# Attention scores of two heads as four alternating 64-row products each, from stacked high and low tiles, with a maxima row as the fourth and the last block's causal mask applied as a minimum

## The chip, the cores and the metric

The kernel runs on 8 cores of one Trainium2 chip, four for each of the two batch rows. A core has five engines with instruction streams of their own: PE (TensorE, matrix products; weight loads are shown apart as PEld), DVE (VectorE), ACT (ScalarE), POOL (GpSimd) and SP (SyncE, which issues the DMAs here). They meet only through semaphores. The metric is the time of one execution on the device, in microseconds, of the slowest core; lower is better.

## What is computed

```python
xn  = layernorm(x)                       # x is [2, 1024, 128]
out = x + branch(xn) + decoder(xn)
# branch: a gated linear recurrence over the tokens gives Q and K, then softmax attention, 16 heads of 8
# decoder, 4 layers:
h = rms(x, ln1_w); q, k, v = h @ wq, h @ wk, h @ wv       # 16 query heads, 4 key/value heads, of 64
q = q*cos + rot_half(q)*sin;  k = k*cos + rot_half(k)*sin
scores = einsum('bhqd,bhkd->bhqk', q, k) / sqrt(64) + causal_bias
x = clip(x + (softmax(scores) @ v) @ wo, -100, 100)
h = rms(x, ln2_w); top 2 of 8 experts, each silu(h @ wg[e]) * (h @ wu[e]) @ wd[e], FF 256
x = clip(x + moe(h), -100, 100)
```

## The kernel before

**Stages.** A core computes all 1024 tokens of its batch row in the first three decoder layers (`layer_block`, three times), and in the last layer only its own 256 tokens, every fourth (`last_block`). Ahead of them stand the recurrence and the branch's attention (`full_attention_block`), beside which the first layer's queries and keys are already made. Between one layer's attention and the next lie its experts, beside which the next layer's first queries and keys are made.

**A layer's attention** goes over 16 pairs of heads (8 pairs for the first half of the queries, qc=0, then 8 for the second, qc=1), each over tiles of 128 keys: 3 steps a pair in qc=0, 7 in qc=1, so 24 + 56 = 80 steps. In each step s PE makes the transposed scores of both heads (`score(s)`, 128 keys x 512 queries a head, one PSUM bank a head, `pair_bank[0]`, no second buffer), ACT takes their exponentials out of these banks (`exponentials(s)`, line 1018, one instruction a head), POOL masks the diagonal block, DVE and POOL share the additions for the denominators (`add`), and two steps later PE multiplies the probabilities with the values (`mix`, line 1107). PE's order in a step is score(s), units, mix(s-2), units. The "units" are all the rest: `coarse` (line 725, the scores of high parts alone in the other orientation, from which DVE takes each query's maximum, lines 517 and 519), `maxima`, `denominators`, `query`, `key`, `value`, `output` and `norm`. A table that is built ahead (`UNITS_AT`) sets after which step each stands, and every engine goes through it in the same order. In the diagonal's second pair of key tiles one "double" step does two tiles of 256 queries.

**Precision.** The products are of fp32r operands, so q and k are each split: `high` (ACT) casts the rotated 128x512 tile, whose upper 64 rows are one head and lower 64 the other, and `low` (DVE) subtracts the cast from it. In `q1`/`k1` there is a tile for each head: for keys, high part in the head's own rows and low part in the other 64; for queries, high part in both halves of the rows. One 128-row product k1 x q1 gives hi*hi + lo*hi. The tile pair `k2`/`q2` holds the high key and low query in one half, and in the other a row of ones (keys) against a row of minus the maxima (queries), which two DMAs a pair write (`shift_rows`, SP, from `maxrow`); k2 x q2 gives hi*lo and the shift. So there are two products a head and step:

```python
for i in range(2):
    if s:
        pe.wait_ge(m.s_probs, 2 * s - 1 + i)       # this head's exponential of step s-1
    for x, (stationary, moving) in enumerate(((m.k1, m.q1), (m.k2, m.q2))):
```

**Last block.** 4 groups of 2x2 heads with 8 key tiles give 32 steps. There the causal mask is a third product between the two (line 1645, identity x `own_mask_r`, 0 or -1e9), and the additions wait for the exponentials alone.

Of the kernel before, what the change touches and what calls it, by code (L numbers as in the profile page):

```python
# [8 lines left out]
F32 = mybir.dt.float32  # L9
# [34 lines left out]
FAR = -1e9  # L44

# [354 lines left out]
def shift_rows(sp, m, plan, h):  # L400
# [6 lines left out]
    for i in range(2):  # L407
        row = HEAD_ROWS[1 - i].start
        sp.dma_start(m.q2[slot][i][row:row + 1, :].rearrange("o (q c) -> o q c", c=P).bitcast(F32),
                     m.maxrow[h % 2][4 * i:4 * i + 4, :].bitcast(F32)).then_inc(m.s_shift[slot], 16)  # L410
# [53 lines left out]
def high(act, m, plan, r):  # L464
# [8 lines left out]
    for i, rows in enumerate(HEAD_ROWS):  # L473
        part = m.rotated[r % ROPES][rows, :]
        if kind == "key":
            gp = plan.ropes[r][2]
            act.copy(m.k2[k_slot(x)][gp][i][rows, :], part)
            copy = act.copy(m.k1[k_slot(x)][gp][i][rows, :], part)
        else:
            copy = act.copy(m.q1[q_slot(x)][i][rows, :], part)  # L480
    copy.then_inc(m.s_high, 1)


def low(dve, m, plan, r):

    kind, x = plan.ropes[r][0:2]
    dve.wait_ge(m.s_high, r + 1)
    for i, rows in enumerate(HEAD_ROWS):
        part, other = m.rotated[r % ROPES][rows, :], HEAD_ROWS[1 - i]
        if kind == "key":  # L490

            k1 = m.k1[k_slot(x)][plan.ropes[r][2]][i]
            last = dve.tensor_tensor(k1[other, :], part, k1[rows, :].bitcast(F32), ALU.subtract)  # L493
        else:

            q1, q2 = m.q1[q_slot(x)][i], m.q2[q_slot(x)][i]
# [193 lines left out]
def tensor_unit(pe, m, plan, n):  # L690
# [23 lines left out]
    elif kind == "coarse":  # L714
# [7 lines left out]
        for i, rows in enumerate(HEAD_ROWS):  # L722
            if before[i] is not None:
                released(pe, m, plan, *before[i])
            mm = pe.matmul(m.bank[plan.banks[n][i]][:, 0:keys], m.q1[q_slot(h)][i][rows, qb * P:(qb + 1) * P],  # L725
                           m.k1[k_slot(kh)][gp][i][rows, 0:keys], start=True, stop=True)
# [45 lines left out]
def layer_block(nc, m, d, layer):  # L772
# [9 lines left out]
    with nc.Block() as block:  # L782
# [283 lines left out]
        def _(pe):  # L1066
            def score(s):
# [3 lines left out]
                if kt == 0:  # L1071
# [4 lines left out]
                    if plan.shifts_until(h):  # L1076
                        pe.wait_ge(m.s_shift[q_slot(h)], 2 * 16 * plan.shifts_until(h))
                kh = k_slot(kh)
                blocks = [(kt, HALF // 2, 0), (kt + 1, HALF // 2, HALF // 2)] if is_double(s) else [(kt, first_query(s), first_query(s))]
                for i in range(2):  # L1080
                    if s:

                        pe.wait_ge(m.s_probs, 2 * s - 1 + i)

                    for x, (stationary, moving) in enumerate(((m.k1, m.q1), (m.k2, m.q2))):
                        for t, q0, column in blocks:
                            mm = pe.matmul(scores[:, i * HALF + column:i * HALF + column + HALF - q0], stationary[kh][gp][i][:, t % HT * P:(t % HT + 1) * P],  # L1087
                                           moving[slot][i][:, q0:HALF], start=(x == 0 and t == kt), stop=(x == 1), skip_group_check=True)
                    mm.then_inc(m.s_scores, 1)
# [172 lines left out]
def last_block(nc, m, d, out):  # L1262
# [12 lines left out]
    with nc.Block() as block:  # L1275
        @block.sync
        def _(sp):
# [3 lines left out]
            for unit in plan.units:  # L1281
# [8 lines left out]
                elif unit[0] == "maxima":  # L1290
                    g = unit[1]
                    sp.wait_ge(m.s_maxrow, g + 1)
                    for i in range(2):
                        row = HEAD_ROWS[1 - i].start
                        sp.dma_start(m.q2[g][i][row:row + 1, :].rearrange("o (q c) -> o q c", c=P).bitcast(F32),
# [11 lines left out]
        def _(dve):  # L1307
# [21 lines left out]

            def add(s):  # L1330
                g, kt = divmod(s, TT)
                q0 = kt * OWN_ROWS
                dve.wait_ge(m.s_probs, 2 * (s + 1))
# [90 lines left out]
        def _(pool):  # L1424
            def add(s):
                g, kt = divmod(s, TT)
                q0 = kt * OWN_ROWS
                pool.wait_ge(m.s_probs, 2 * (s + 1))
# [27 lines left out]
            pool.tensor_copy(m.own_mask_r[:, :], m.own_mask[:, :]).then_inc(m.s_set, 1)  # L1456
# [1085 lines left out]
```

## Time and profile before

| | |
|---|---|
| time before, median of 3 runs | 1513.37 us (1511.24 to 1519.15) |
| profiled execution, span of its slowest core (core 2) | 1512.5 us |
| spans of the eight cores | 1492.4 to 1512.5 us |
| PE busy | 1291.6 us |
| DVE busy | 1050.0 us |
| ACT and POOL busy | 717.3 and 715.9 us |
| mean granted clock of core 2's TensorE | 0.917 |

The profile is of one execution of its own, and this page gives no time for it beside the span of its slowest core, which lies 0.9 us below the median of the runs. "Busy" counts instructions from start to end; PE's overlap in the pipeline, so that a busy PE is not at its peak. The granted clock is a share of full speed: 1.0 is 2.4 GHz, 0.5 is 1.2 GHz.

### The profile page before, as it was taken

How to read it: one execution, taken by the hardware profiler on the slowest of the kernel's cores; microseconds unless marked ns; L12 is line 12 of the kernel's file. 1: busy time of each engine (PE TensorE's matmuls, PEld its weight loads, DVE VectorE, ACT ScalarE, POOL GpSimd, SP SyncE). 2: the span in 40 equal slices, each digit the busy share in tenths (PEclk: the TensorE clock that was granted, in tenths of full speed). 3: DMA queues.
4: the chain of work that ended last, by engine and by line, in shares of the span. 5: the costliest groups of instructions: out<-in, count | busy, mean ns of one | idle time of the engine just before them, and what ended most of it. 6: DMA issues, size and time to landing. Idle time of an engine off the chain costs nothing. (4 is left out here: it accounts for less than half of the span.)

```text
span 1512.5 us, 20857 instructions; the slowest of 8 cores (1492.4 to 1512.5 us)
## 1 busy us (share of the span) xinstructions
PE 1291.6 (85%) x6542; PEld 766.2 (51%) x6542; DVE 1050.0 (69%) x2172; ACT 717.3 (47%) x1252; POOL 715.9 (47%) x750
## 2 busy tenths in 40 slices
PE   4757688998998887889999998787998999976996
PEld 2423344453446764435344577544453446863556
DVE  4954668779964666685998445878779974647844
ACT  3338555546554343554554443455545543325442
POOL 0005157466674351565566633447466664414541
PEclk9978698999999998889999999898999999986898
DMA  4002030000000222100000012130000000213001
GB/s 119 1 0 61 8 84 22 8 22 8 15 22 28 67 74 70 29 8 15 15 15 8 22 53 69 48 82 25 8 22 8 15 22 22 73 53 98 15 1 46
DMA packets 56924, 52.24 MB, mean 35 GB/s; under 512 B 10960, under 2 KB 45936, under 8 KB 56816
## 3 DMA queue, kind: packets, MB, share of 16 engines
q1 hardware_dynamic: 56816, 50.91, 12.4%
q8 instruction: 54, 0.88, 0.3%
q14 instruction: 54, 0.44, 0.1%
HBM read 32.58 MB, written 0.13 MB: 22 GB/s over the span
## 5 line engine op out<-in xcount | busy, mean ns | idle before, releaser
L1087 PE MATMUL banks<-q,k 128*128 128x512 f32 (+2 forms) x1152 | 297.0, 388 | 18.4 <-ACT probs L1018 11.3
L1018 ACT ACTIVATE probs<-banks 128x512 f32<-128x512 f32 (+1 forms) x384 | 199.0, 568 | 153.0 <-PE banks L1087 151.0
L1087 PEld LDWEIGHTS banks<-q,k 128*128 128x128 f32 x1152 | 184.4, 194 | 131.8 <-issue 70.3
L820 DVE TENSOR_TENSOR prob_sum<-prob_sum,probs 128x384 f32<-128x384 f32 (+1 forms) x192 | 196.3, 1022 | 51.5 <-POOL probs L934 39.5
L946 POOL TENSOR_TENSOR prob_sum<-prob_sum,probs 128x384 f32<-128x384 f32 (+1 forms) x192 | 221.2, 1152 | 5.1 <-POOL prob_sum L946 4.4
L1107 PE MATMUL banks<-probs,values 128*64 128x512 f32 (+3 forms) x960 | 192.3, 498 | 0.0
L725 PE MATMUL banks<-k,q 64*128 64x512 f32 (+3 forms) x576 | 141.5, 453 | 47.1 <-DVE maxima L519 29.8
L517 DVE TENSOR_REDUCE earlier<-banks 128x1 f32<-128x512 f32 x192 | 123.2, 683 | 55.8 <-PE banks L725 55.3
L953 POOL TENSOR_TENSOR mixed<-mixed,recip 128x512 f32<-128x512 f32 x48 | 64.6, 1346 | 187.9 <-ACT recip L622 187.9
L725 PEld LDWEIGHTS banks<-k,q 64*128 64x128 f32 x576 | 61.7, 193 | 163.7 <-issue 99.1
L934 POOL TENSOR_SCALAR_AFFINE_SELECT probs<-probs 128x256 f32<-128x256 f32 x168 | 88.5, 539 | 96.7 <-ACT probs L1018 96.4
L864 DVE TENSOR_TENSOR probs<-banks,prob_sum 128x1024 f32<-128x1024 f32 x48 | 58.7, 1223 | 90.0 <-ACT prob_sum L1042 66.4
L519 DVE CUSTOM_DVE_ANT_0 unused<-banks,causal 128x128 bf16<-128x128 f32 (+1 forms) x192 | 86.3, 487 | 48.0 <-PE banks L725 45.5
L461 POOL TENSOR_TENSOR rotated<-rotated,swapped 128x512 f32<-128x512 f32 x68 | 97.7, 1436 | 34.7 <-DVE rotated L451 30.1
L458 POOL TENSOR_TENSOR swapped<-swapped,sin 128x512 f32<-128x512 f32 x64 | 89.0, 1391 | 48.0 <-DMA swapped<-raw 48.0
L519 DVE CUSTOM_DVE_ANT_0 unused<-banks,causal,earlier 128x128 bf16<-128x128 f32 (+1 forms) x192 | 97.6, 545 | 19.4 <-PE banks L725 17.3
L1160 PE MATMUL banks<-wd,probs 128*128 128x128 f32 x768 | 100.2, 286 | 8.9 <-DVE x L872 8.9
L1042 ACT ACTIVATE prob_sum<-banks 128x1024 f32<-128x1024 f32 x48 | 49.3, 1027 | 120.6 <-PE banks L1127 120.5
L1160 PEld LDWEIGHTS banks<-wd,probs 128*128 128x128 f32 x768 | 97.1, 201 | 17.6 <-issue 15.2
L1127 PE MATMUL banks<-h_hi,k 128*128 128x512 f32 x264 | 96.1, 418 | 0.4 <-POOL k L966 0.4
L498 DVE TENSOR_TENSOR q<-rotated,q 64x512 fp32r<-64x512 f32 x104 | 82.3, 791 | 1.4
L480 ACT CAST q<-rotated 64x512 fp32r<-64x512 f32 x104 | 64.1, 616 | 36.6 <-POOL rotated L461 35.1
(260 smaller groups left out, 2227.9 us busy)
## 6 DMA issues: line engine op xcount, KB each, us to landing
swapped<-raw SPq DMA_DIRECT2D x272, 64.0 KB, 2.0
wgu<-in_wg_dram SPq DMA_DIRECT2D x56, 128.0 KB, 2.1
wgu<-in_wu_dram SPq DMA_DIRECT2D x56, 128.0 KB, 2.3
wd<-in_wd_dram SPq DMA_DIRECT2D x56, 128.0 KB, 2.3
wq<-in_wq_pairs_dram SPq DMA_DIRECT2D x4, 512.0 KB, 3.6
wo<-in_wo_pairs_dram SPq DMA_DIRECT2D x4, 512.0 KB, 3.9
q<-maxrow SPq DMA_DIRECT2D x104, 2.0 KB
mixed<-in_x_dram SPq DMA_DIRECT2D x1, 512.0 KB, 4.3
```

The lines of the kernel that those rows point to most:

```text
L458: pool.tensor_tensor(to, to, rope_tables(m, plan.ropes[r])[1], ALU.mult).then_inc(m.s_sin, 1)
L461: pool.tensor_tensor(m.rotated[r % ROPES][:, :], m.rotated[r % ROPES][:, :], to, ALU.add).then_inc(m.s_rotated, 1)
L517: dve.reduce_max(m.earlier[:, i, qb:qb + 1], bank[:, 0:HALF], AX.X).then_inc(m.s_max, 1)
L519: dve.tensor_tensor_reduce(out=m.unused[i][:, 0:keys], in0=bank[:, 0:keys], in1=m.causal[:, HALF - keys:HALF], scale=1.0, scalar=m.earlier ...
L725: mm = pe.matmul(m.bank[plan.banks[n][i]][:, 0:keys], m.q1[q_slot(h)][i][rows, qb * P:(qb + 1) * P], m.k1[k_slot(kh)][gp][i][rows, 0:keys] ...
L820: dve.tensor_tensor(to, to, m.probs[s % PROBS][:, 0, column:column + HALF - q0], ALU.add).then_inc(m.s_add_v, 1)
L946: pool.tensor_tensor(to, to, m.probs[s % PROBS][:, 1, column:column + HALF - q0], ALU.add).then_inc(m.s_add_p, 1)
L1018: act.activation(to[:, i, q0:HALF], scores[:, i * HALF + q0:(i + 1) * HALF], ACT.Exp, scale=1.0 / math.sqrt(HD)).then_inc(m.s_probs, 1)
L1087: mm = pe.matmul(scores[:, i * HALF + column:i * HALF + column + HALF - q0], stationary[kh][gp][i][:, t % HT * P:(t % HT + 1) * P], moving ...
L1107: mm = pe.matmul(heads[i * HD:(i + 1) * HD, q0:HALF], m.values[k_slot(kh)][:, (kt + x) % 4, g * HD:(g + 1) * HD], probs[:, i, column:colum ...
L1127: mm = pe.matmul(bank[:, f * HALF:(f + 1) * HALF], weight[slot][:, cols], h[b][:, :], start=(x == 0), stop=(x == len(terms) - 1))
L1160: mm = pe.matmul(m.down_bank[:, tt * C:(tt + 1) * C], m.act_in[i % 2][:, f * HALF + tt * P:f * HALF + (tt + 1) * P], m.wd[:, i % WRING, f, ...
```

## The change

Each rotated tile is now kept whole: `qh`, `ql`, `kh`, `kl` are 128x512 tiles with one head in rows 0 to 63 and the other in rows 64 to 127. `high` becomes one cast and `low` one subtraction of the whole tile. The maxima row moves to a tile of its own (`shift_row`, zero elsewhere), against a constant tile `one`. The scores of a head are four products of 64 rows, the two heads in turn; the step waits once, for both exponentials of the step before; the wait for the maxima row moves from the head of the pair's first step to just ahead of the fourth product. In the last block the mask product goes, and a new DVE instruction (`mask(s)`) takes the minimum of the diagonal columns' exponentials with 3e38 or 0; `add` on DVE and POOL and `mix` on PE wait for it.

```diff
-    for i, rows in enumerate(HEAD_ROWS):                       # high
-        part = m.rotated[r % ROPES][rows, :]
-        if kind == "key":
-            act.copy(m.k2[k_slot(x)][gp][i][rows, :], part)
-            copy = act.copy(m.k1[k_slot(x)][gp][i][rows, :], part)
-        else:
-            copy = act.copy(m.q1[q_slot(x)][i][rows, :], part)
-    copy.then_inc(m.s_high, 1)
+    act.copy(to[:, :], m.rotated[r % ROPES][:, :]).then_inc(m.s_high, 1)
...
-    for i, rows in enumerate(HEAD_ROWS):                       # low
-        if kind == "key":
-            last = dve.tensor_tensor(k1[other, :], part, k1[rows, :].bitcast(F32), ALU.subtract)
-        else:
-            dve.tensor_copy(q1[other, :], q1[rows, :].bitcast(F32))
-            last = dve.tensor_tensor(q2[rows, :], part, q1[rows, :].bitcast(F32), ALU.subtract)
-    last.then_inc(m.s_low, 1)
+    dve.tensor_tensor(lo[:, :], m.rotated[r % ROPES][:, :], hi[:, :].bitcast(F32), ALU.subtract).then_inc(m.s_low, 1)
...
-                for i in range(2):                             # layer_block, score
-                    if s:
-                        pe.wait_ge(m.s_probs, 2 * s - 1 + i)
-                    for x, (stationary, moving) in enumerate(((m.k1, m.q1), (m.k2, m.q2))):
-                        for t, q0, column in blocks:
-                            mm = pe.matmul(...)
-                    mm.then_inc(m.s_scores, 1)
+                if s:
+                    pe.wait_ge(m.s_probs, 2 * s)
+                terms = ((m.kh[kh][gp], m.qh[slot]), (m.kl[kh][gp], m.qh[slot]), (m.kh[kh][gp], m.ql[slot]), (m.one, m.shift_row[slot]))
+                for x, (stationary, moving) in enumerate(terms):
+                    if x == 3 and kt == 0 and plan.shifts_until(h):
+                        pe.wait_ge(m.s_shift[slot], 2 * 16 * plan.shifts_until(h))
+                    for t, q0, column in blocks:
+                        keys = slice(0, P) if x == 3 else slice(t % HT * P, (t % HT + 1) * P)
+                        for i, rows in enumerate(HEAD_ROWS):
+                            mm = pe.matmul(scores[:, i * HALF + column:i * HALF + column + HALF - q0], stationary[rows, keys],
+                                           moving[rows, q0:HALF], start=(x == 0 and t == kt), stop=(x == 3), skip_group_check=True)
+                            if x == 3 and t == blocks[-1][0]:
+                                mm.then_inc(m.s_scores, 1)
...
+            def mask(s):                                       # last_block, DVE
+                g, kt = divmod(s, TT)
+                dve.wait_ge(m.s_probs, 2 * (s + 1))
+                v = m.probs[s % PROBS] if kt else m.prob_sum[g % 3]
+                part = v[:, :, :].rearrange("p i (j q) -> p (i j) q", j=2)[:, :, kt * OWN_ROWS:(kt + 1) * OWN_ROWS]
+                dve.tensor_tensor(part, part, m.own_mask[:, :].unsqueeze(1).broadcast_to([P, 4, OWN_ROWS]), ALU.min).then_inc(m.s_masked, 1)
...
             for s in range(steps + ADD_LAG):                   # last_block, DVE
+                if 0 < s <= steps:
+                    mask(s - 1)
                 if s >= ADD_LAG and (s - ADD_LAG) % TT:
                     add(s - ADD_LAG)
...
-                    pe.matmul(to[:, :, q0:q0 + OWN_ROWS], m.ident_r[:, :], m.own_mask_r[:, :].unsqueeze(1).broadcast_to([P, 2, OWN_ROWS]),
-                              start=False, stop=False, skip_group_check=True)
```

In the last block `score` takes the same form as above, `add` and `mix` wait on `s_masked`, and the two copies that made `own_mask_r` and `ident_r` on POOL go. In the branch's attention POOL sets 5 tiles to zero and 2 rows to one, where it set 16 half tiles and 8 rows. The DMAs are the same ones in the same order.

PE, in the queries' second half of a layer, one step with its units. Before, with `q_2` and `k_0` the tiles of one pair (their last digit the head):

```order
L1087 MATMUL banks<-q_20,k_000 128x512 [waits probs]
L1087 MATMUL banks<-q_20,k_000 128x512
L1087 MATMUL banks<-q_21,k_001 128x512 [waits probs]
L1087 MATMUL banks<-q_21,k_001 128x512
L758 MATMUL banks<-prob_sum,ones 64x512 [waits add_p,masked,add_v,max]
```

After:

```order
L1080 MATMUL banks<-qh,kh 128x512 [waits probs]
L1080 MATMUL banks<-qh,kh 128x512
L1080 MATMUL banks<-qh,kl 128x512 x2
L1080 MATMUL banks<-ql,kh 128x512 x2
L1080 MATMUL banks<-shift_row,one 128x512 x2
L749 MATMUL banks<-prob_sum,ones 64x512 [waits add_p,masked,add_v,max]
```

Four products with a wait at each head have become eight with one wait ahead of all; what follows on PE is unchanged.

DVE, in a layer, where the low part of a new query stands between two instructions of the maxima. Before:

```order
L517 TENSOR_REDUCE earlier<-banks 128x1 [waits unit]
L517 TENSOR_REDUCE earlier<-banks 128x1
L497 CAST q_00<-q_00 64x512 [waits high]
L498 TENSOR_TENSOR q_00<-rotated,q_00 64x512
L497 CAST q_01<-q_01 64x512
L498 TENSOR_TENSOR q_01<-rotated,q_01 64x512
L519 ISA unused,maxima<-banks,causal,earlier 128x512 [waits max,unit]
```

After:

```order
L508 TENSOR_REDUCE earlier<-banks 128x1 [waits unit]
L508 TENSOR_REDUCE earlier<-banks 128x1
L490 TENSOR_TENSOR ql<-rotated,qh 128x512 [waits high]
L510 ISA unused,maxima<-banks,causal,earlier 128x512 [waits max,unit]
```

Four instructions ahead of the maxima have become one.

DVE, in the last block, after the cosines of a query. Before:

```order
L451 TENSOR_TENSOR rotated<-raw,mixed 128x512 [waits low,raw]
L1339 TENSOR_TENSOR prob_sum<-prob_sum,probs 128x2x192 [waits add_v,pv,probs]
L1339 TENSOR_TENSOR prob_sum<-prob_sum,probs 128x2x160 [waits add_v,pv,probs]
```

After:

```order
L452 TENSOR_TENSOR rotated<-raw,mixed 128x512 [waits low,raw]
L1330 TENSOR_TENSOR probs<-probs,own_mask 128x4x32 [waits probs]
L1341 TENSOR_TENSOR prob_sum<-prob_sum,probs 128x2x192 [waits add_v,pv,masked]
L1330 TENSOR_TENSOR probs<-probs,own_mask 128x4x32 [waits probs]
L1341 TENSOR_TENSOR prob_sum<-prob_sum,probs 128x2x160 [waits add_v,pv,masked]
```

A minimum of the step before stands ahead of each addition, and the addition waits for the masks.

## Rows read from the trace of the kernel before

**Rows 1.** The page, part 1: busy time, share of span, instructions.

```profile
PE 1291.6 (85%) x6542; PEld 766.2 (51%) x6542; DVE 1050.0 (69%) x2172; ACT 717.3 (47%) x1252; POOL 715.9 (47%) x750
```

**Rows 2.** By stage: length; PE, PEld, DVE, ACT, POOL busy; clock, DMA share, GB/s.

```profile
192.00:288.00 96.00, 84.22 (x400) 44.12 (x401) 72.74 (x180) 54.12 (x104) 57.90 (x66) 0.89 0.17 45
288.00:463.00 175.00, 166.65 (x829) 85.17 (x829) 139.54 (x268) 90.14 (x172) 109.19 (x104) 0.99 0.06 15
463.00:587.00 124.00, 101.31 (x542) 81.04 (x538) 74.14 (x171) 47.77 (x63) 46.92 (x46) 0.93 0.18 51
...
1402.00:1472.00 70.00, 64.95 (x358) 38.76 (x355) 47.85 (x88) 31.15 (x78) 37.20 (x41) 0.90 0.03 8
```

**Rows 3.** Waits of PE over the span: us in total, times, longest us.

```profile
PE banks L725 <- DVE maxima L519: 29.8, 18, 3.5
...
PE banks L768 <- DVE maxima L519: 14.2, 11, 4.2
...
PE banks L1087 <- ACT probs L1018: 11.3, 9, 1.6
```

**Rows 4.** Groups by form: busy us, mean ns, idle before and what ended it.

```profile
L498 DVE TENSOR_TENSOR q<-rotated,q 64x512 fp32r<-64x512 f32 x104 | 82.3, 791 | 1.4
L480 ACT CAST q<-rotated 64x512 fp32r<-64x512 f32 x104 | 64.1, 616 | 36.6 <-POOL rotated L461 35.1
...
L451 DVE TENSOR_TENSOR rotated<-raw,cos 128x512 f32<-128x512 f32 x64 | 58.8, 925 | 16.3 <-ACT raw L607 15.6
...
L497 DVE CAST q<-q 64x512 fp32r<-64x512 f32 x104 | 53.7, 516 | 8.3 <-ACT q L480 6.2
...
L493 DVE TENSOR_TENSOR k<-rotated,k 64x512 fp32r<-64x512 f32 x32 | 31.6, 987 | 6.0 <-ACT k L478 5.3
...
L477 ACT CAST k<-rotated 64x512 fp32r<-64x512 f32 x32 | 19.7, 616 | 15.9 <-POOL rotated L461 15.6
```

**Rows 5.** DVE's busy time in line 498 from 192 to 288.

```profile
192.00:288.00 96.00, 11.41 (x12) 0.89 0.17 45
```

**Rows 6.** Timeline of DVE from 655.4, of PE at 660.7 (start, duration).

```profile
656.19 1.40 DVE L498 TENSOR_TENSOR q<-rotated,q 64x512 fp32r<-64x512 f32 x1
```
```profile
660.75 0.47 PE L725 MATMUL banks<-k,q 64*128 64x128 f32 x1 [3.54 <-DVE maxima L519]
```

**Rows 7.** Timeline of PE: pitch, one pair of 64-row products, units before scores.

```profile
571.07 0.39 PE L1127 MATMUL banks<-h_lo,k 128*128 128x512 f32 x1
571.30 0.39 PE L1127 MATMUL banks<-h_hi,k 128*128 128x512 f32 x1
```
```profile
833.70 0.49 PE L725 MATMUL banks<-k,q 64*128 64x512 f32 x2
```
```profile
668.28 0.62 PE L725 MATMUL banks<-k,q 64*128 64x256 f32 x4
668.83 0.97 PE L1087 MATMUL banks<-q,k 128*128 128x384 f32 x4
```
```profile
663.05 0.38 PE L768 MATMUL banks<-ident,maxima 128*8 128x128 f32 x1
663.08 0.77 PE L1087 MATMUL banks<-q,k 128*128 128x512 f32 x1
```

**Rows 8.** Timeline of two steps without units: PE, then ACT.

```profile
845.07 1.19 PE L1087 MATMUL banks<-q,k 128*128 128x512 f32 x4
...
846.99 1.19 PE L1087 MATMUL banks<-q,k 128*128 128x512 f32 x4
```
```profile
845.90 1.08 ACT L1018 ACTIVATE prob_sum<-banks 128x512 f32<-128x512 f32 x2 [1.03 <-PE banks L1087]
```

**Rows 9.** Last block, groups by form: the mask product, the smallest additions.

```profile
L1645 PE MATMUL banks<-own_mask_r,ident_r 128*128 128x64 f32 x64 | 14.6, 228 | 0.0
```
```profile
L1339 DVE TENSOR_TENSOR prob_sum<-prob_sum,probs 128x128 f32<-128x128 f32 x4 | 2.8, 710 | 0.7 <-ACT probs L1510 0.4
...
L1339 DVE TENSOR_TENSOR prob_sum<-prob_sum,probs 128x64 f32<-128x64 f32 x4 | 1.1, 269 | 0.9 <-ACT probs L1510 0.7
```

More of the change, by code:

```diff
@@ L724, in tensor_unit @@
                 released(pe, m, plan, *before[i])
-            mm = pe.matmul(m.bank[plan.banks[n][i]][:, 0:keys], m.q1[q_slot(h)][i][rows, qb * P:(qb + 1) * P],
-                           m.k1[k_slot(kh)][gp][i][rows, 0:keys], start=True, stop=True)
+            mm = pe.matmul(m.bank[plan.banks[n][i]][:, 0:keys], m.qh[q_slot(h)][rows, qb * P:(qb + 1) * P],
+                           m.kh[k_slot(kh)][gp][rows, 0:keys], start=True, stop=True)
         mm.then_inc(m.s_unit, 1)
@@ L1632, in score @@
                     pe.wait_ge(m.s_low, max(plan.rope_count(u) for u in (("own_query", g), ("key", 0, gp), ("key", 1, gp))))
-                    pe.wait_ge(m.s_shift[g], 2 * 16)
-                if s == 0:
-                    pe.wait_ge(m.s_set, 2)
-                for i in range(2):
-                    if s:
-                        pe.wait_ge(m.s_probs, 2 * s - 1 + i)
-                    to = by_head(scores[:, i * HALF:(i + 1) * HALF])
-                    keys = slice(kt % HT * P, (kt % HT + 1) * P)
-                    pe.matmul(to[:, :, q0:], m.k1[kh][gp][i][:, keys], by_head(m.q1[g][i][:, :])[:, :, q0:], start=True, stop=False,
-                              skip_group_check=True)
-                    pe.matmul(to[:, :, q0:q0 + OWN_ROWS], m.ident_r[:, :], m.own_mask_r[:, :].unsqueeze(1).broadcast_to([P, 2, OWN_ROWS]),
-                              start=False, stop=False, skip_group_check=True)
-                    mm = pe.matmul(to[:, :, q0:], m.k2[kh][gp][i][:, keys], by_head(m.q2[g][i][:, :])[:, :, q0:], start=False, stop=True,
-                                   skip_group_check=True)
-                    mm.then_inc(m.s_scores, 1)
+                if s:
+                    pe.wait_ge(m.s_probs, 2 * s)
+                keys = slice(kt % HT * P, (kt % HT + 1) * P)
+                terms = ((m.kh[kh][gp], m.qh[g]), (m.kl[kh][gp], m.qh[g]), (m.kh[kh][gp], m.ql[g]), (m.one, m.shift_row[g]))
+                for x, (stationary, moving) in enumerate(terms):
+                    if x == 3 and kt == 0:
+                        pe.wait_ge(m.s_shift[g], 2 * 16)
+                    for i, rows in enumerate(HEAD_ROWS):
+                        mm = pe.matmul(by_head(scores[:, i * HALF:(i + 1) * HALF])[:, :, q0:], stationary[rows, slice(0, P) if x == 3 else keys],
+                                       by_head(moving[rows, :])[:, :, q0:], start=(x == 0), stop=(x == 3), skip_group_check=True)
+                        if x == 3:
+                            mm.then_inc(m.s_scores, 1)
             def mix(s):
@@ L1736, in lasting_tensors @@
     m.given = m.mixed_room[:, 4 * HALF:6 * HALF].rearrange("p (t c) -> p t c", c=C)
-def keys(m, name):
-    return [[[m.sb(f"{name}_{kh}{gp}{i}", [P, HALF], F32R) for i in range(2)] for gp in range(NKV // 2)] for kh in range(K_RING)]
 def queries(m, name):
-    return [[m.sb(f"{name}_{slot}{i}", [P, HALF], F32R) for i in range(2)] for slot in range(Q_RING)]
+    return [m.sb(f"{name}_{slot}", [P, HALF], F32R) for slot in range(Q_RING)]
 def decoder_tensors(m):
     m.values = [m.sb(f"values{i}", [P, 4, NKV * HD]) for i in range(K_RING)]
-    m.k1 = keys(m, "k1")
+    m.kh, m.kl = [], []
+    for kh in range(K_RING):
+        for part, name in ((m.kh, "kh"), (m.kl, "kl")):
+            part.append([m.sb(f"{name}_{kh}{gp}", [P, HALF], F32R) for gp in range(NKV // 2)])
     m.raw = [m.sb(f"raw{i}", [P, HALF]) for i in range(ROPES)]
@@ L1788, in decoder_tensors @@
     m.wq, m.wk, m.wv = m.sb("wq", [C, NH // 2, P]), m.sb("wk", [C, NKV // 2, P]), m.sb("wv", [C, NKV * HD])
-    m.q1 = queries(m, "q1")
+    m.qh, m.ql, m.shift_row = queries(m, "qh"), queries(m, "ql"), queries(m, "shift_row")
+    m.one = m.sb("one", [P, P], F32R)
 def branch_weights(m):
@@ L2500, in own_arrays @@
         "own_causal": np.where(seen, 0.0, FAR).astype(np.float32),
-        "own_mask": np.where(np.arange(P)[:, None] <= rows, 0.0, FAR).astype(np.float32),
+        "own_mask": np.where(np.arange(P)[:, None] <= rows, BOUND, 0.0).astype(np.float32),
         "own_pick": (np.arange(P)[:, None] == rows).astype(np.float32),
```

61 lines of the change are left out of this document (26 added, 35 removed).

## The prediction, as recorded before the run

> **What bounds the kernel now.** I read busy time by engine first: PE is at 1291.6 us of 1512.5, DVE at 1050.0, ACT at 717.3 and POOL at 715.9 [rows 1]. PE is the engine to follow, but the share is an average, so busy time by stage comes next [rows 2]. In the second half of a layer's attention (288 to 463) PE is busy 166.65 of 175 us: 8.4 us are idle, and only less PE work shortens it much. In the first half (192 to 288) it is busy 84.22 of 96, idle 11.8, at a granted clock of 0.89; here DVE with 72.74 us holds it up. Beside the experts (463 to 587) PE is idle 22.7 of 124. The stages come three times. PE's waits say for what: for DVE's maxima 29.8 us ahead of the coarse units and 14.2 ahead of the maxima's own transposes; for the exponentials only 11.3 ahead of the scores [rows 3]. So the maxima lie late on DVE, and the timeline shows why: ahead of one lie the four instructions of a query's low part, one of 1.40 us, and PE stands 3.54 us behind them [rows 6]. The profiled execution's slowest core took 1512.5 us, 0.9 below the median; the sum is made on 1512.5 and carried to 1513.4. About 0.5% (7.6 us) is what a measurement tells from no change.
>
> **Low and high parts.** The low parts cost DVE 82.3 + 53.7 + 31.6 = 167.6 us in 240 instructions of 64 rows [rows 4]. 68 of 128 rows take their place (104/2 queries, 32/2 keys). The nearest row is L451, also two inputs of 128x512, at 925 ns [rows 4]: 68 x 0.92 = 63, so some 105 us of DVE go. The bounds: as dear as L493's 987 ns gives 67; as cheap as the half-tile mean of 791 ns gives 54. ACT's casts are 64.1 + twice 19.7 (L478, the second key cast, is like L477) = 103.5 us; 68 of 0.6 leave 41, 62 go [rows 4]. What the path gets is read by stage. First half: the twelve subtractions of queries take 11.41 us there, 0.95 each and dearer than their mean [rows 5]; with twelve casts and two key parts at their means, 6.2 and 2.0 [rows 4], low parts are 19.6. Seven of 0.85 make 6, so some 14 go from a DVE that stands ahead of PE. PE was idle 11.8, of which not all is DVE's; I give back 10.5. The second half has as many low parts, but PE's idle 8.4 limits it; 5 come back. Beside the experts (two keys, four queries) it is 4 of the idle 22.7, since silu and the weights' parts share in that wait. The first block has the same six and a rest that ACT and POOL set: 2, and POOL's memsets lie under that work.
>
> **Scores on PE.** A 128-row product of 512 columns follows its like by 0.23 us [rows 7]. Two 64-row products on different row halves together take 0.49 [rows 7]; four 128-row products take 1.19, and 1.19 - 3 x 0.23 = 0.50, so a pair costs what one cost [rows 7, 8]. Four pairs are then 0.92 as before. What changes is the neighbourhood. Four coarse products (2 of 256 and 2 of 512 columns) are followed by the scores after 0.55 us [rows 7], where their columns take 0.12 + 0.23 = 0.35: 0.20 is the cost of going from 64-row to 128-row products. After a 128-row unit the scores start 0.03 later [rows 7]. The new scores share the coarse form, so 0.2 falls away where coarse units touch scores, 28 times before them and 46 after in a layer's 80 steps, and comes on where 128-row units do, 18 and 14 times: net 42 x 0.2 = 8.4 us a layer, if PE bounds every such place. I take 2.5 in the first half and 6 in the second. If the 0.20 were half of that at most places, because the new pairs' own loads show, 4 a layer would be left; with both halves bound by PE everywhere it is the 8.4.
>
> **The wait.** Both heads now wait for both exponentials, and the heads' last products end together. A step with nothing beside it is then 1.19 to the scores' end, 0.10 to start ACT, 1.08 for two exponentials, 0.05 back: 2.42 to 2.45. Today such a step is 846.99 - 845.07 = 1.92 [rows 8]: 0.5 dearer. But most steps carry a coarse unit or more and take 2.3 to 3.0 or longer for PE's own work, and there the wait is covered; behind the waiting scores stand the mixes and units, and DVE's maxima wait for these. I count about 8 to 10 bare steps a layer, nearly all in the second half: +4. If the cover were gone in all 56 steps, 0.2 to 0.5 each make 11 to 28 a layer. Moving the shift wait behind six products hides up to 1 us where the row lands late, rarely: nothing.
>
> **Last block.** The mask product shows 14.6 us for 64, 0.23 each [rows 9], most of it tail beside the next product; between its columns (64 of 512, 0.03) and all of 0.23 I take 0.12, so 64 x 0.12 = 7.7 (2 to 14.6) leave PE, busy 64.95 of 70 [rows 2]. The minimum is unknown: 128 elements a row, between 269 ns (64-column addition) and 710 (128-column) [rows 9]; I take 0.4, since a form of 4x32 is nearest to the 128 columns without the contention. 32 make 13 on DVE (8.6 to 23), busy 47.85 of 70, less 8 from low parts. It stands one step before mix needs it. Gain 3. At its start the key casts on ACT halve and more, and the shift wait overlaps products: 4.
>
> **Sum.** Per layer: first half -10.5 - 2.5 = -13; second half -5 - 6 + 4 = -7; experts -4 (next to another layer's attention twice). So -39 - 21 - 8, first block -2, last block -4 - 3: -77. 1513.4 - 77 = **1436**. The terms' bounds: the returned idle could be 60% of this or half as much again (the clock of 0.89 rises if PE stands less), so 1395 to 1470 for this case.
>
> **Rivals.** *Mostly absorbed* (0.13): another thing is late next. POOL's additions and ropes are long (57.90 of 96 in the first half [rows 2]) and the serial loop of scores and exponentials bites in 22 steps a layer rather than 9. Half of the low and high parts' 56 us stays away (28), and 13 steps x 0.5 x 3 layers are 20 more: -77 + 28 + 20 = -29, **1485**. Against it: PE waits 44 us for maxima and 11 for exponentials [rows 3]. *Weight loads show* (0.09): a pair's load of keys for its next product can't hide behind the products of its own row half, at 0.10 of the 0.20 above, three times a step and seven in a double one: 64 x 0.3 + 16 x 0.7 = 30 a layer, 91, and 10 in the last block, in steps bound by PE. -77 + 100 is +23; with idle as cover **1510**, and this is the no-change case. Against it: the four coarse products at 668.28 take 0.62 [rows 7], which is their columns' 0.35 and the tail of 1.19 - 4 x 0.23 = 0.27 [rows 8], with nothing over for a second load.
> The Trainium skill has a rule that speaks for this rival: a weight load overlaps products in flight only when its row group differs from theirs ("TensorE: Matmul & The Clock Gate", What overlaps and what doesn't). Each head's next load finds its own half in flight, so read strictly the sum would be this rival's 1510, and by the trace's row, which doesn't agree, the forecast's 1436.
> *Serial loop heavy* (0.05), slower: in `exponentials` the rest of ACT's queue (casts, copies of 0.6) now falls inside every step's round. It decides when more than 0.5 us a step comes on in the 56 steps of the second half, 3 x 56 x 0.6 = 100 against the 77: **1535**. *The halves don't overlap in the score groups* (0.04), slower: 4 x 0.23 more a step, 240 steps, about +220 with part under idle: **1630**. Against it is the coarse pair of 0.49, the same form. The change not doing what it says has no room: the instructions are gone from the order.
>
> **How the numbers follow.** Forecast 0.66, absorbed 0.13, weight loads 0.09, loop 0.05, halves 0.04, and 0.03 for better than 1395. The range 1390 to 1495 takes in the forecast's and the absorbed case, and leaves out the last three and the tail, 2 in 10. Faster by over 0.5%: 0.66 + 0.13 + 0.03 + a third of the weight-load case = 0.85. Within 0.5%: 0.05. Slower: 0.10.
>
> **What the changed profile would show.** Low parts: 68 DVE instructions of 0.7 to 1.0 us, PE's waits for maxima halved or better from 44 us, PE idle in the first half under 5 us. Scores: 8 products in 1.19 us, 0.23 from pair to pair; if pairs stand 0.33 apart, the weight-load case holds; if each of 8 stands 0.23 from the next, the halves don't overlap. After coarse units, scores within 0.03. Bare steps of 2.4 to 2.45 us and PE's waits for exponentials up from 11.3 to 20 to 40 us; over 80 would be the loop. Wrong altogether if DVE's busy time falls by 100 us and the stages keep their lengths.

## The result and the profile after

The changed kernel takes 1444.24 us (median of 4 runs), the kernel before beside it 1512.3; the ratio is 0.9534, with a 95% interval of 0.9501 to 0.9568. Forecast were 1436 and a gain of 77 us; 68 came, inside the range. The profiled span of the slowest core is 1444.2 us against 1512.5. In some executions, whatever the kernel, one die gets a lower clock and the time is longer, and where such runs are among those of an experiment (e5, e7, e9, e10, e11), the times of its other runs are given in place of the median.

Busy time, part 1 of the page, to be held against [rows 1]:

```profile
PE 1250.8 (87%) x7758; PEld 750.9 (52%) x7758; DVE 951.1 (66%) x2032; ACT 650.2 (45%) x1152; POOL 701.1 (49%) x731
```

DVE lost 99 us (forecast 105) and ACT 67 (62). The low and high parts by form, after (busy us, mean ns, idle before):

```profile
L490 DVE TENSOR_TENSOR ql<-rotated,qh 128x512 fp32r<-128x512 f32 x52 | 45.5, 879 | 2.0 <-ACT qh L478 1.8
...
L478 ACT CAST qh<-rotated 128x512 fp32r<-128x512 f32 x52 | 32.1, 620 | 47.3 <-POOL rotated L462 47.1
...
L1330 DVE TENSOR_TENSOR probs<-probs,own_mask 128x128 f32<-128x128 f32 x28 | 18.5, 661 | 4.7 <-ACT probs L1512 4.7
...
L490 DVE TENSOR_TENSOR kl<-rotated,kh 128x512 fp32r<-128x512 f32 x16 | 13.1, 820 | 4.6 <-ACT kh L478 4.5
```

These are 59 us of low parts where [rows 4] had 168. The last block's minimum (line 1330) took 661 ns, where 400 was assumed. PE's waits, against [rows 3]:

```profile
PE banks L1080 <- ACT probs L1009: 22.7, 52, 1.3
...
PE banks L716 <- DVE maxima L510: 17.4, 10, 3.4
...
PE banks L749 <- POOL prob_sum L937: 8.8, 5, 2.0
```

The waits for maxima went from 29.8 + 14.2 us to 17.4, and those for the exponentials doubled. PE is idle 7.3 us in the first half below (84.80 - 77.50), where under 5 were expected. By stage, on core 1 (length; PE, PEld, DVE, ACT, POOL busy; clock, DMA share, GB/s), against [rows 2], whose boundaries lie up to 2 us off these:

```profile
186.30:271.10 84.80, 77.50 (x530) 41.22 (x529) 59.75 (x163) 46.53 (x94) 56.33 (x66) 0.96 0.18 48
271.10:444.30 173.20, 162.55 (x1081) 85.06 (x1082) 127.61 (x245) 84.33 (x163) 107.63 (x104) 0.99 0.06 15
444.30:558.20 113.90, 100.66 (x548) 81.16 (x544) 66.09 (x159) 42.43 (x54) 47.45 (x46) 0.91 0.21 57
```

In the second half PE is busy 4 us less, but the stage is only 1.8 us shorter: idle has come back. Cores differ by a few us a stage through their clock, so the stages are compared in one table, from the profiled executions. A stage begins with its first exponential; second halves and the last block's steps end with their last one. Each number is the median over the eight cores, summed over the three layers (two for the experts). The experiments stand in it too, and the changed kernel profiled a second time (e12), which shows what the same kernel's stages differ by: 3 us ahead of the last block, 1.4 in the second halves.

| | up to layer 0 | first halves | second halves | experts | to last block | its steps | end |
|---|---|---|---|---|---|---|---|
| before | 194.2 | 285.8 | 525.6 | 249.0 | 133.2 | 69.4 | 42.1 |
| after | 186.3 | 259.1 | 522.3 | 227.1 | 131.5 | 67.5 | 44.5 |
| after, again (e12) | 187.1 | 258.2 | 520.9 | 227.4 | 128.5 | 67.5 | 44.5 |
| forecast of the difference | -2 | -39 | -21 | -8 | -4 | -3 | 0 |
| measured (after - before) | -7.9 | -26.7 | -3.3 | -21.9 | -1.7 | -1.9 | +2.4 |
| e3, low parts back | 190.3 | 280.7 | 531.7 | 240.9 | 132.0 | 76.0 | 44.6 |
| e4, low and high parts back | 194.3 | 285.3 | 540.8 | 246.0 | 134.4 | 74.4 | 44.0 |
| e6, 128-row scores, one wait | 184.6 | 258.9 | 510.2 | 227.1 | 130.1 | 67.5 | 44.4 |
| e9, the same, heads alternating | 185.6 | 260.0 | 516.9 | 227.7 | 129.3 | 67.6 | 44.6 |
| e1, a wait for each head | 186.1 | 260.5 | 517.2 | 227.6 | 129.6 | 68.9 | 44.6 |

The total was near, its parts were not: the experts gave nearly three times what was forecast, the second halves a sixth.

Part of this is TensorE's clock. The median core of the kernel before had 1.2 GHz for 223 us of its execution, that of the changed kernel for 150: in the experts 34 and 13, in the first halves 62 and 28.

For the second halves two steps without units show why. PE of the changed kernel, then ACT (start, duration, idle before); [rows 8] are the same steps before:

```profile
421.42 0.50 PE L1080 MATMUL banks<-qh,kh 64*128 64x512 f32 x2 [0.34 <-ACT probs L1009]
421.73 0.42 PE L1080 MATMUL banks<-qh,kl 64*128 64x512 f32 x2
421.96 0.42 PE L1080 MATMUL banks<-ql,kh 64*128 64x512 f32 x2
422.19 0.41 PE L1080 MATMUL banks<-shift_row,one 64*128 64x512 f32 x2
...
423.82 0.51 PE L1080 MATMUL banks<-qh,kh 64*128 64x512 f32 x2 [0.42 <-ACT prob_sum L1009]
...
426.28 0.50 PE L1080 MATMUL banks<-qh,kh 64*128 64x512 f32 x2 [0.45 <-ACT probs L1009]
```
```profile
422.68 1.09 ACT L1009 ACTIVATE prob_sum<-banks 128x512 f32<-128x512 f32 x2 [1.41 <-PE banks L1080]
425.14 1.08 ACT L1009 ACTIVATE probs<-banks 128x512 f32<-128x512 f32 x2 [1.37 <-PE banks L1080]
```

Behind the first pair of a group (0.31 and 0.35 us; the 128-row form has the same, 0.33 in e6 below) the pairs follow each other by 0.23 us, so the halves overlap and no weight load shows. But a step takes 426.28 - 423.82 = 2.46 us against 1.92: the first exponential starts only when all four pairs are through, then PE waits for both. In the second half 17 of a layer's 56 steps now take 2.43 to 2.50 us (median over cores and layers).

### The profile page after: what moved, and what is told of

It is laid out like the page before. It is cut to its first block and busy times, and to the rows that moved or that the text cites. A ratio compares the mean times of both kernels' runs of the same rounds, so it can differ in the third digit from the quotient of the medians.

```text
span 1444.2 us, 23023 instructions; the slowest of 8 cores (1428.2 to 1444.2 us)
## 1 busy us (share of the span) xinstructions
PE 1250.8 (87%) x7758; PEld 750.9 (52%) x7758; DVE 951.1 (66%) x2032; ACT 650.2 (45%) x1152; POOL 701.1 (49%) x731
## 5 line engine op out<-in xcount | busy, mean ns | idle before, releaser
L811 DVE TENSOR_TENSOR prob_sum<-prob_sum,probs 128x384 f32<-128x384 f32 (+1 forms) x192 | 193.7, 1009 | 62.7 <-POOL probs L925 42.1
L508 DVE TENSOR_REDUCE earlier<-banks 128x1 f32<-128x512 f32 x192 | 123.2, 683 | 67.6 <-PE banks L716 67.5
L716 PE MATMUL banks<-kh,qh 64*128 64x512 f32 (+3 forms) x576 | 125.7, 402 | 23.8 <-DVE maxima L510 17.4
L1080 PE MATMUL banks<-qh,kh 64*128 64x512 f32 (+2 forms) x576 | 115.9, 417 | 33.8 <-ACT probs L1009 22.7
L1080 PEld LDWEIGHTS banks<-qh,kh 64*128 64x128 f32 x576 | 55.0, 190 | 134.3 <-issue 58.2
L716 PEld LDWEIGHTS banks<-kh,qh 64*128 64x128 f32 x576 | 62.8, 194 | 99.9 <-issue 64.3
L1154 PE MATMUL banks<-wd,probs 128*128 128x128 f32 x768 | 96.9, 280 | 8.9 <-DVE x L863 8.9
L1154 PEld LDWEIGHTS banks<-wd,probs 128*128 128x128 f32 x768 | 94.1, 195 | 17.8 <-issue 15.3
L1080 PE MATMUL banks<-shift_row,one 64*128 64x512 f32 (+2 forms) x576 | 98.6, 355 | 0.0
L1080 PE MATMUL banks<-ql,kh 64*128 64x512 f32 (+2 forms) x576 | 97.9, 353 | 0.0
L1080 PE MATMUL banks<-qh,kl 64*128 64x512 f32 (+2 forms) x576 | 97.7, 353 | 0.0
```

The source lines that it names most:

```text
L508: dve.reduce_max(m.earlier[:, i, qb:qb + 1], bank[:, 0:HALF], AX.X).then_inc(m.s_max, 1)
L716: mm = pe.matmul(m.bank[plan.banks[n][i]][:, 0:keys], m.qh[q_slot(h)][rows, qb * P:(qb + 1) * P], m.kh[k_slot(kh)][gp][rows, 0:keys], star ...
L811: dve.tensor_tensor(to, to, m.probs[s % PROBS][:, 0, column:column + HALF - q0], ALU.add).then_inc(m.s_add_v, 1)
L1154: mm = pe.matmul(m.down_bank[:, tt * C:(tt + 1) * C], m.act_in[i % 2][:, f * HALF + tt * P:f * HALF + (tt + 1) * P], m.wd[:, i % WRING, f, ...
```

## The experiments

Theory 1: the serial loop of scores and exponentials has swallowed what PE saved. Theory 2, formed after the first eight: it does so because both heads end together. The rival to both: PE's own products, with the changes between 64-row and 128-row ones, set the steps. What DVE and ACT won is tried apart from that.

**e1 and e2: is the loop of scores and exponentials the bound?**

```diff
-                if s:
-                    pe.wait_ge(m.s_probs, 2 * s)
...
                         for i, rows in enumerate(HEAD_ROWS):
+                            if s and x == 0 and t == kt:
+                                pe.wait_ge(m.s_probs, 2 * s - 1 + i)
```

> The changed kernel with one edit: the first product of each head waits for its own exponential alone (head 0's for exponential 2s-1, head 1's for 2s), in the layers and in the last block; order and number of products stay. Theory 1 (the serial loop of scores and exponentials at 2.45 us a step bounds the second half of the queries, so that PE's savings there don't reach the end): head 0's first product now runs beside the second exponential, head 0 ends one slot of 0.23 us ahead of head 1, and a bare or single-coarse step falls from 2.45 to about 2.2 to 2.3; some 30 such steps in each of three layers and 10 in the last block at 0.12 to 0.2 give 12 to 20 us, so about 1426 to 1432. Rival (PE's own products bound these steps): no step shorter by more than 0.05, 1440 to 1446.

Measured: 1440.08 us, ratio 0.9543 (0.9518 to 0.9568), the changed kernel's own within the interval. The total is in the rival's range and not in theory 1's, but the steps did get shorter, which the rival excluded: the mechanism holds, its size doesn't. PE of e1, the same steps:

```profile
421.47 0.81 PE L1079 MATMUL banks<-qh,kh 64*128 64x512 f32 x2
...
423.70 0.78 PE L1079 MATMUL banks<-qh,kh 64*128 64x512 f32 x2
...
425.91 0.81 PE L1079 MATMUL banks<-qh,kh 64*128 64x512 f32 x2
```

A step is 2.21 us, but only the second halves gain, from 522.3 (520.9 in e12) to 517.2. In steps with more units the time is the same with either wait (a step with one coarse unit of 128 keys and a query takes 3.02 us in both), and a step with one coarse unit of 512 keys went from 2.45 only to 2.38.

e2 puts two of head 0's products ahead of head 1's first.

```diff
+                ahead = 2
+                order = sorted((n + (ahead if i else 0), i, n) for i in range(2) for n in range(len(each)))
```

> The changed kernel, but in the layers head 0's first two products stand ahead of head 1's first (then the two alternate, and head 1's last two stand alone), each head waiting for its own exponential alone. Where PE waits for exponentials this hides two slots of 0.23 us: a bare step 2.0 us. Where PE is the bound it adds two slots (0.46) to each step. Theory 1 expects the bare and single-coarse steps at 2.0 to 2.3, but the steps with two units and with denominators 0.3 to 0.46 longer: over a layer's 80 steps some 35 gain 0.2 to 0.45 and 35 lose 0.3 to 0.46, so 1435 to 1460. Rival (PE bounds nearly all): all lose, 1513 or above (240 x 0.46 = 110 us more than 1444, some of it in idle).

1442.01 us, ratio 0.9545 (0.9524 to 0.9566), inside theory 1's range and far below the rival's. Neither the gain of bare steps nor the 0.46 us for PE-bound ones shows in the sum. That the latter is missing is explained by e7.

**e3, e4 and e11: the low and high parts put back.**

```diff
+    for rows in HEAD_ROWS:                                     # low, e3 and e4
+        if kind != "key":
+            dve.tensor_copy(m.spare[q_slot(x)][rows, :], hi[rows, :].bitcast(F32))
+        last = dve.tensor_tensor(lo[rows, :], m.rotated[r % ROPES][rows, :], hi[rows, :].bitcast(F32), ALU.subtract)
...
+    for rows in HEAD_ROWS:                                     # high, e4 and e11
+        if kind == "key":
+            act.copy(m.spare_a[k_slot(x)][plan.ropes[r][2]][rows, :], m.rotated[r % ROPES][rows, :])
+        copy = act.copy(to[rows, :], m.rotated[r % ROPES][rows, :])
```

> The changed kernel with the low parts on DVE again as many instructions as before: two subtractions of 64 rows, and for a query two copies of 64 rows ahead of them, which go to a tile that nothing reads. ACT's cast stays one, the scores stay as changed. If the low parts on DVE carry most of the gain, 50 of the 68 us come back: about 1490, with the stages beside the experts 8 to 10 us longer each and PE's waits for maxima again at 40 us. If the scores' form or ACT's casts carry it, under 15 come back: 1445 to 1460.

> As the kernel before this one, and ACT's casts too as many as before: two of 64 rows for a query, four for a key (two to a tile that nothing reads). What is left of the change is the scores' form, the merged wait and the last block's minimum. If my sum had the parts right, the scores' form is worth 25 (2.5 + 6 a layer) less 12 for the wait, and 3 in the last block: 1495 to 1500. If the loop floor swallows it, 1508 to 1520. The length of the first block tells whether the 8 us won there are the low and high parts' (it is then 70 us again) or POOL's fewer memsets' (it stays at 62).

> The changed kernel with ACT's casts alone as many as before (two of 64 rows for a query, four for a key); the low part stays one subtraction. With the low parts back too, the casts cost 32 us more (from e3 to e4); with the low parts short there is more cover on the way from cast to maxima. If the two add up, 1475; if the casts cost only because DVE was late as well, 1450 to 1460.

e3: 1500.13 us, ratio 0.9934 (0.9916 to 0.9952): 56 us of the 68 are back. e4: 1533.06 us, ratio 1.0146 (1.0109 to 1.0184), slower than the kernel before. Both cases that were expected, up to 1520, are missed. So the low and high parts together are worth 89 us, and what is left of the change (scores, merged wait, last block) costs 22 beside the old parts. Nearly all of these 22 stand in the second halves (540.8 against 525.6), the last block's steps (+5) and the end. The first stretch is 194.3 again, so the 8 us won there are the low and high parts', not the memsets'. With the low parts back, the last block's steps are longer than before (76.0 in e3 and 74.4 in e4, against 69.4), though the mask product is gone; no run parts the minimum from the scores' form there. PE's waits in e4:

```profile
PE banks L1088 <- ACT probs L1017: 32.6, 54, 2.6
PE banks L724 <- DVE maxima L518: 25.8, 14, 3.8
...
PE banks L724 <- ACT recip L619: 11.8, 9, 2.6
PE banks L724 <- ACT qh L481: 11.2, 7, 2.3
...
PE banks L767 <- DVE maxima L518: 10.1, 9, 3.5
```

The casts stand in ACT's queue between exponentials, so, as I read these waits, a longer cast delays both the maxima and the next step.

The 89 us are not idle time alone. e4 and the changed kernel have the same 7758 products, but in e4 PE is busy longer with them: 1272.3 us against 1236.7 by the median core, with 243 us at 1.2 GHz against 150. Part 1 of e4's page, to be held against the changed kernel's above, then the first experts' stretch on e4's slowest core and on core 2 of the changed kernel (the last three numbers: clock, DMA share, GB/s):

```profile
PE 1275.7 (83%) x7758; PEld 759.2 (50%) x7758; DVE 1056.5 (69%) x2204; ACT 715.0 (47%) x1252; POOL 704.9 (46%) x731
```
```profile
470.10:593.60 123.50, 101.27 (x548) 81.15 (x544) 73.63 (x173) 48.48 (x64) 47.27 (x46) 0.94 0.20 53
```
```profile
446.30:560.30 114.00, 98.69 (x548) 78.53 (x544) 68.14 (x159) 42.33 (x54) 47.71 (x46) 0.96 0.21 58
```

So of the 83.3 us between the median spans of the two profiled executions (1522.1 and 1438.8), 35.6 are PE's own time, shorter at a better clock, and 47.7 are idle that went. No run held the clock fixed; this split is read from the traces.

e11 came to 1483.41 and 1491.51 us, ratio 0.9825 (0.9795 to 0.9855): some 40 us or more for the casts alone, above both of the expected cases. But its clock was low, in the profiled execution 0.89 to 0.90 on every core where the changed kernel's had 0.93 to 0.95. Those cores of its five runs that had 0.93 or more took 1458 to 1471 us, by their median some 25 more than the median core of the changed kernel (1438.8). With the 55 between that core and e3's (1494.0) this is 80, near the 83 of e4's: the two add up.

**e5, e6 and e9: the scores' form.**

```diff
+                terms = ((m.kh[kh][gp], m.qh[slot]), (m.one, m.shift_row[slot]))
+                for i in range(2):                             # e5: wait 2 * s - 1 + i; e6: wait 2 * s
+                    ...
+                            mm = pe.matmul(..., stationary[:, keys], moving[:, q0:HALF], start=(x == 0 and t == kt), stop=(x == 1), ...)
```

> The changed kernel with its new low and high parts, but the layers' scores again as two products of 128 rows a head (high x high, and the constant tile x the maxima row), in the old order, with each head's own wait and the wait for the maxima row at the head of the pair. It leaves out the two products with low parts and sums both heads in one score, so that only its time counts. This is the low and high parts alone. By my sum, without the scores' 25 us and without the merged wait's 12: 1449 + 8 = about 1457. If the loop floor swallows the scores' gain, this kernel is as fast as the changed one or faster: 1435 to 1445.

> As the kernel before this one, and both heads wait for both exponentials, as in the change (for head 1 its own wait is the same; head 0 waits longer). Against the one before it this prices the wait alone. Expected: bare steps 1.92 to 2.4, single-coarse steps up to 0.2 to 0.25 longer, together 12 to 25 us a run: 1470 to 1480 by the sum's 12, up to 1485 if the loop bounds most steps of the second half. If the wait costs nothing: the same as the one before it within 4 us.

> As e6_rows128_one_wait (two 128-row products a head, one wait for both exponentials; low-part products left out and both heads summed in one score), but the two heads' products alternate, so that head 0 ends one slot of 0.23 us ahead of head 1 and not two. Theory 2 (what the new scores cost is that both heads end together, so that the first exponential starts at the end of all): head 0 is one slot later, a bare step goes from 1.98 to about 2.2, half way to the changed kernel's 2.46, and the run goes up by 5 to 8 us from e6's 1433.7, so 1439 to 1442. Rival (it is the 64-row form beside 128-row units, 0.2 a switch): the same as e6 within 3 us.

These three kernels leave out the two products with low parts and add both heads into one score; only their time counts. e5's two runs are 1432.7 and 1435.7 us, at the foot of the case in which the loop swallows the scores' gain. e6: 1433.66 us, ratio 0.9448 (0.9404 to 0.9493). So the one wait costs nothing in this order, against an expected 12 to 25, and two 128-row products a head in the old order are about 11 us faster than the changed kernel's scores. That is a price and not a kernel to be had: the old products need high and low parts laid out anew for each head, by the very instructions that the change saves. e6's bare step is 1.98 us, though it waits for both exponentials, because head 0 is ready two slots ahead of head 1:

```profile
420.47 0.50 PE L1078 MATMUL banks<-qh,kh 128*128 128x512 f32 x1
...
422.44 0.49 PE L1078 MATMUL banks<-qh,kh 128*128 128x512 f32 x1
...
424.42 0.50 PE L1078 MATMUL banks<-qh,kh 128*128 128x512 f32 x1
```

e9, the same products with the heads alternating, has them 2.17 us apart:

```profile
423.25 0.71 PE L1078 MATMUL banks<-qh,kh 128*128 128x512 f32 x2 [0.22 <-ACT probs L1009]
...
425.42 0.72 PE L1078 MATMUL banks<-qh,kh 128*128 128x512 f32 x2 [0.20 <-ACT prob_sum L1009]
```

Its second halves are 6.7 us longer than e6's, of the 12.1 between e6 and the changed kernel (10.7 with e12); its two runs are 1437.34 and 1444.79 us. That is theory 2: when both heads end together, the first exponential starts late. In bare steps each slot by which head 0 ends later costs itself: 1.98 us in e6, 2.22 in e9, 2.46 in the changed kernel (medians). Over the whole second halves the other half of the 12 may also hold something of the 64-row form's own; the runs don't part these.

**e7: the heads' products apart.** Order and wait as in e2, with `ahead = len(each)`.

> The changed kernel, with the layers' four products of head 0 all ahead of the four of head 1, each head waiting for its own exponential. If two 64-row products overlap only when they are on different halves and next to each other, a step's scores take eight slots of 0.23 us rather than four: PE gets 0.93 x 240 = 223 us more, part of it in waits that fall away: 1580 to 1650. If weight loads inside a half were hidden only by alternation, each product would stand 0.33 from the next rather than 0.23. If the halves overlap however they are ordered, 1440 to 1450.

It has one run to be compared, 1454.11 us: 10 more than the changed kernel and not 136 or more. PE in a bare step, where head 1 had to wait for its exponential:

```profile
430.05 0.50 PE L1082 MATMUL banks<-qh,kh 64*128 64x512 f32 x1
430.39 0.39 PE L1082 MATMUL banks<-qh,kl 64*128 64x512 f32 x1
430.54 0.50 PE L1082 MATMUL banks<-qh,kh 64*128 64x512 f32 x1
430.63 0.39 PE L1082 MATMUL banks<-ql,kh 64*128 64x512 f32 x1
430.86 0.39 PE L1082 MATMUL banks<-shift_row,one 64*128 64x512 f32 x1
430.88 0.39 PE L1082 MATMUL banks<-qh,kl 64*128 64x512 f32 x1
```
```profile
430.39 0.18 PEld L1082 LDWEIGHTS banks<-ql,kh 64*128 64x128 f32 x1
```

Head 1's first product, fifth in the program, starts at 430.54, ahead of head 0's third and fourth. The halves run side by side however they are written. Head 0's first slot is 0.34 us, as at the start of the other groups (0.31 to 0.35); the next is 0.24, though the weights for it (the PEld line) were loaded from 430.39 on, beside head 0's own second product and for the most part before head 1's first at 430.54. So a load for a half with its own product in flight is hidden too. The kernel is slower in the double steps (2.80 us against 2.49, medians over cores and layers), with eight products of 256 queries a head; that eight are too many to be passed at once is my reading and wasn't tried. In steps of one tile it is about 2 us a layer faster than the changed kernel, in the doubles about 4 slower.

**e8: no minimum.** `mask` is not called, and `add` and `mix` of the last block wait on `s_probs`.

> The changed kernel without the minimum in the last block: nothing masks there, and the additions and the mixes wait for the exponentials alone. It leaves out the last layer's causal mask. The minimum is 661 ns for each of 32, 21 us of DVE; PE waits for it 4.3 us in the profile. If that is its price on the path: 4 to 6 us faster than the changed kernel, all of it in the last block's steps (67.5 to 62). If it is hidden, within 2 us.

1443.39 us, ratio 0.9529 (0.946 to 0.9599), and the last block's steps are 66.4 us by the table's measure, against 67.5. Within 2 us: beside the short low parts the minimum is hidden, though it is dearer than assumed.

**e10: one exponential for both heads.**

```diff
+                act.wait_ge(m.s_scores, 2 * s + 2)
+                act.activation(to[:, :, q0:HALF], scores[:, :].rearrange("p (i q) -> p i q", i=2)[:, :, q0:HALF], ACT.Exp, ...).then_inc(m.s_probs, 2)
```

> The changed kernel, and since both heads' scores end together, one exponential over both banks (128x1024) takes the place of two of 128x512, in the layers and in the last block. Two took 1.08 us; an ACT instruction of 128x1024 in the experts takes 1.03. So a step at the loop's floor is shorter by 0.05, and by perhaps another 0.05 for one start: theory 1 (the loop bounds 20 to 30 steps a layer) expects 3 to 8 us, so 1436 to 1441 where the changed kernel has 1444. If the loop bounds few steps: within 2 us. Against it: what begins on head 0's half before head 1's is done (none of the adds or mixes does) would wait longer; slower by more than 3 us is expected by neither.

> The changed kernel itself, beside the three above on the same chip, so that small differences are read against it there: 1444 within 4 us.

e10's fastest runs are 1442.62 and 1443.85 us, three more lie at 1453.85 to 1460.28; ratio 0.9583 (0.9544 to 0.9622). The changed kernel beside it took 1445.3, ratio 0.9553 (0.9533 to 0.9572). No gain shows, against an expected 3 to 8 us: the one instruction takes 1.02 us for 1.08, and a bare step 2.43 for 2.46, by medians. No kernel that computes the reference was clearly faster than the changed one.

## Why the prediction was right in its sum and wrong in its parts

- *Low and high parts* (returned idle 10.5, 5 and 4 us a stage, 2 and 4 beside, 60 in all): mechanism right, size too small; e4 against the changed kernel measures 89. The mis-sized terms are the experts (4 forecast, 11 measured a time) and the first block (2 and 8). In the experts' stretch of the kernel before, PE's waits held most of the answer:

```profile
PE banks L768 <- DVE maxima L519: 4.2, 1, 4.2
PE banks L725 <- DVE maxima L519: 3.8, 3, 1.8
...
PE banks L725 <- ACT q L480: 2.3, 1, 2.3
```

These waits for maxima and casts sum to 10.3 us, and all are gone. I gave them away to silu and the weights, for which PE waits elsewhere in the stage. In the first halves 8.9 us a layer came against 13. And the sum had no term for the clock: it names it only beside its range. Idle that returned was 48 us, below the 60; the 36 us by which the same products became shorter made up for it.
- *Scores on PE* (-8.4 us a layer from 42 saved changes between 64-row and 128-row products) failed, in its term of 6 us for the second halves. The saving is there where nothing waits: a double step with one coarse unit takes, from its scores to the next, 340.25 - 337.97 = 2.28 us in e1, against 359.84 - 357.37 = 2.47 before. But in the changed kernel the same step took 340.37 - 337.81 = 2.56, with 0.22 of it a wait for the exponentials. PE before, in the changed kernel and in e1:

```profile
357.37 1.22 PE L1087 MATMUL banks<-q,k 128*128 128x256 f32 x8
...
359.84 0.73 PE L1087 MATMUL banks<-q,k 128*128 128x512 f32 x2
```
```profile
337.81 0.50 PE L1080 MATMUL banks<-qh,kh 64*128 64x256 f32 x4
...
340.37 0.50 PE L1080 MATMUL banks<-qh,kh 64*128 64x512 f32 x2 [0.22 <-ACT probs L1009]
```
```profile
337.97 0.50 PE L1079 MATMUL banks<-qh,kh 64*128 64x256 f32 x4
...
340.25 0.69 PE L1079 MATMUL banks<-qh,kh 64*128 64x512 f32 x2
```

The saving and the loop can't both be booked on the same step, and I added them as if they stood on different ones.
- *The wait* (+4 us a layer, 8 to 10 bare steps): 2.46 us a bare step was right. The merged wait alone makes little of it (e6: 1.98 against 1.92); the rest comes with the alternation, by which both heads end together (e9), and about half of that goes again if each head waits for its own exponential (e1: 2.21). The count of steps was too low: 17 in a layer's second half and not 8 to 10 in all, among them the double steps and the steps with one coarse unit, which the prediction held to be covered by PE's own work. Scores and wait together were booked at -13.5 us; 128-row scores beside the new parts (e6) make them +11, and e4, which takes in the last block, +22.
- *The last block's minimum* at 0.4 us was 0.66, and hidden (e8). The block's start gave 2 of 4 us (5 by e12, so this is not sure), its steps 2 of 3.
- *The rivals.* Weight loads did not show and the halves overlapped: pairs stand 0.23 us apart. The Trainium skill's rule by which the first was priced ("TensorE: Matmul & The Clock Gate", What overlaps and what doesn't) is not borne out in its strict reading: the pitch was 0.24 us in e7, too, where a load had almost only its own half's product in flight. "Serial loop heavy" was the mechanism that was at work, some 11 to 22 us and not 100. Of "mostly absorbed" the loop's part came nearly as priced (17 steps a layer where it has 22); that half of the low and high parts' gain stays away did not.

So a gain under-booked by 29 us and a loss booked as a gain, off by 25 to 39, cancelled. That the sum was only 8 us off was luck.

## What to carry to other kernels

When two products on the two halves of the rows replace one, PE's own time stays the same, but ask when the first result is ready: two heads that end together cost the engine behind them the head start that the old order gave (here 0.24 us a slot in bare steps). Before booking a saving and a new wait on a loop, put both on the same step and take the longer path, step kind by step kind. A stretch's idle is worth what its own list of waits says, not a share of it by feel. And where PE's idle goes, look at the granted clock as well: here it gave back 36 us beside the 48 of idle.

## What the hardware showed

- Products of 64 rows start ahead of earlier ones of the program that are on the other half of the rows (e7): at 430.54 the fifth passed the third and fourth.
- The low parts' stalls cost twice: after PE's wait of 4.20 us for a maximum, the granted clock was 0.50 (1.2 GHz), and 16 products of the experts took 3.71 us; on the same core of the changed kernel, where that wait is gone, it was 1.00 (2.4 GHz), and they took 2.02. Before and after, PE's products (start, duration), then the stretch around them (length; PE, PEld, DVE, ACT, POOL busy; clock, DMA share, GB/s):

```profile
575.89 0.37 PE L768 MATMUL banks<-ident,maxima 128*8 128x128 f32 x1 [4.20 <-DVE maxima L519]
576.06 3.71 PE L1160 MATMUL banks<-wd,probs 128*128 128x128 f32 x16
```
```profile
576.00:580.00 4.00, 3.77 (x17) 3.47 (x16) 1.07 (x2) 2.54 (x5) 0.00 (x0) 0.50 0.00 1
```
```profile
550.33 0.27 PE L759 MATMUL banks<-ident,maxima 128*8 128x128 f32 x1
550.45 2.02 PE L1154 MATMUL banks<-wd,probs 128*128 128x128 f32 x16
```
```profile
550.00:554.00 4.00, 2.69 (x21) 2.19 (x20) 2.89 (x8) 0.78 (x2) 0.00 (x0) 1.00 0.00 1
```
